# A reordered last block and first slot, and the first expert rows by plain loads with the addition on VectorE

**Profiler page.** How to read it: one execution, slowest core, us unless ns; L and a number is a source line. 1 busy time by engine, 2 the same in 40 slices (tenths; PEclk the granted TensorE clock), 3 DMA queues, 4 the chain that set the end, 5 groups by cost and what they waited for, 6 DMA issues and landing times. The chain is left out here.

```text
span 779.7 us, 11572 instructions
## 1 busy us (share of the span) xinstructions
PE 651.8 (84%) x3397; PEld 302.0 (39%) x3443; DVE 594.9 (76%) x1049; ACT 481.7 (62%) x728; POOL 422.5 (54%) x518
## 2 busy tenths in 40 slices
PE   1699999837998899889989898804799999999997
PEld 0255555413343344333434343302344444444443
DVE  7788888426785777787877777654799999999874
ACT  5388877506965587547743582102578787887863
POOL 3455576334543366545635475444367767677640
PEclk9799999968999999899989899956999999999999
DMA  6466973149755501541152020001000000000001
GB/s 243 122 192 184 279 215 100 59 88 276 196 167 167 208 1 55 189 162 54 55 187 84 28 82 27 1 0 54 0 14 15 27 14 13 27 13 27 14 15 41
DMA packets 23654, 72.05 MB, mean 92 GB/s; under 512 B 3000, under 2 KB 4024, under 8 KB 22968
## 3 DMA queue, kind: packets, MB, share of 16 engines
q1 hardware_dynamic: 18136, 56.27, 22.7%
q0 software_dynamic: 5472, 15.21, 7.4%
HBM read 62.29 MB, written 9.18 MB: 92 GB/s over the span
## 5 line engine op out<-in xcount | busy, mean ns | idle before, releaser
L1097 PE MATMUL s_ps_gu<-s_xt,gu 128*128 128x512 f16 x352 | 137.6, 391 | 14.4 <-DVE s_ps_gu L1226 13.0
L1098 PE MATMUL s_ps_gu<-s_xt,gu 128*128 128x512 f16 x352 | 136.8, 389 | 0.0
L991 ACT ACTIVATE s_ps_gu<-s_ps_gu,gu_ratio 128x512 f32<-128x512 f32 x88 | 58.2, 661 | 31.3 <-PE s_ps_gu L1098 31.3
L1226 DVE TENSOR_TENSOR s_ps_gu<-s_ps_gu,gu_ratio 128x1024 f32<-128x1024 f32 x44 | 54.1, 1231 | 29.8 <-PE s_ps_gu L1098 29.8
L1139 PE MATMUL s_ps_gu<-down_lo,s_hh 128*128 128x512 bf16 x173 | 68.6, 396 | 0.4
L909 POOL CAST s_hh<-s_h 128x512 bf16<-128x512 f32 x44 | 39.0, 885 | 54.1 <-DVE s_h L1234 53.9
L1140 PE MATMUL s_ps_gu<-down_hi,s_hl 128*128 128x512 bf16 x172 | 68.0, 396 | 0.2
L1138 PE MATMUL s_ps_gu<-down_hi,s_hh 128*128 128x512 bf16 x168 | 66.8, 398 | 0.9 <-POOL s_hl L911 0.7
L1740 PE MATMUL s_ps_g<-tern,s_xqt 128*128 128x512 fp8e4 x256 | 66.5, 383 | 1.0 <-ACT s_xqt L1656 0.9
L1740 PE MATMUL s_ps_u<-tern,s_xqt 128*128 128x512 fp8e4 x256 | 66.6, 383 | 0.0
L1097 PEld LDWEIGHTS s_ps_gu<-s_xt,gu 128*128 128x128 bf16 x352 | 34.9, 99 | 80.0 <-DVE s_ps_gu L1226 18.2
(11 more groups left out here) (281 smaller groups left out, 1584.4 us busy)
## 6 DMA issues: line engine op xcount, KB each, us to landing
stage<-staged SPq DMA_DIRECT2D x52, 512.0 KB, 3.8
s_last_slot<-staged SPq DMA_DIRECT2D x12, 512.0 KB, 4.1
tern<-packed SPq DMA_DIRECT2D x11, 512.0 KB
stage<-ctx_t SPq DMA_DIRECT2D x4, 1024.0 KB, 9.9
out<-resid SPq DMA_DIRECT2D x16, 256.0 KB, 2.0
resid<-x SPq DMA_DIRECT2D x3, 1024.0 KB, 12.6
resid<-rows_after_experts POOLq DMA_DIRECT2D x3, 1024.0 KB, 13.8
tern<-packed SPq DMA_DIRECT2D x8, 352.0 KB
```

The costliest lines, as they stand in the source:

```text
L991: act.activation(ps_g[:, f % BANKS, :], ps_g[:, f % BANKS, :], ACT.Copy, scale=core.gu_ratio[:, f, k:k + 1])\
L1097: pe.matmul(bank, core.gu[:, cols], x_hi, start=(k == 0), stop=False, skip_group_check=True)
L1098: return pe.matmul(bank, core.gu[:, cols], x_lo, start=False, stop=True, skip_group_check=True)
L1226: dve.tensor_tensor(ps_gu[:, f % BANKS], ps_gu[:, f % BANKS], ratio, ALU.mult).then_inc(scaled_by_dve, 1)
```

**Starting point.**

| what | value |
|---|---|
| time, median of 3 runs | 779.89 us (779.67 to 780.15) |
| profiled execution: its own time, its span | 781.48 us, 779.7 us |
| busy: PE, DVE, ACT, POOL | 651.8, 594.9, 481.7, 422.5 us |
| mean granted clock of TensorE | 0.941 |
| one context piece in the last block, DVE (L1302, L1304, L1306, L1308) | 0.75, 0.69, 0.69, 1.23 us |
| the same piece, POOL (L932) | 2.34 us |
| statistics of a tile (L1193, L1195) | 0.69, 0.18 us |
| finish of a tile (L1318 to L1328) | 505.24 to 507.63 us for tile 14 |
| centre (POOL L921), reach (DVE L1332) | 1.57, 0.69 us |

**Computes.**

```python
x = x + tanh(g_xattn[0]) * L0_xattn(layernorm(x), token_ids, ctx, ctx, ctx)   # expert e: (silu(x@W.T) * (x@W.T)) @ W.T
x = x + tanh(g_ffn[0])   * L0_ffn(layernorm(x), fp4 gate/up and down)         # silu(gate) * up, down, y / rms(y)
x = x + tanh(g_xattn[1]) * L1_xattn(layernorm(x), ctx)                        # fp8(x) @ fp8(ctx), fp8 scale from the largest entry
x = x + tanh(g_ffn[1])   * L1_ffn(layernorm(x), ternary gate, up, down)       # rows of x rounded to int8
...
def _fp8_quant_dequant(x):
    amax = jnp.max(jnp.abs(x))
    scale = FP8_E4M3_MAX / jnp.maximum(amax, EPS)
    q = jnp.clip(x * scale, -FP8_E4M3_MAX, FP8_E4M3_MAX).astype(jnp.float8_e4m3fn)
    return q.astype(jnp.float32) / scale
```

**Patch.** First slot: GpSimd computes the first guess of the reciprocal root between gathers 1 and 2, and VectorE makes the low part of slot 0 before it splits the fourth context matrix. Start of stage 2: SyncE loads the first four tiles of expert rows into buffers that are free then, and VectorE adds them to the residual. Last block: context pieces 2 and 3 are made in the hidden loop, each in two halves at two values of f; pieces 4 to 7 are made around the finishes of tiles 12 to 14, again in halves; and the last tile is centred by VectorE.

```diff
--- before.py
+++ after.py
@@ -76,8 +76,8 @@
 LARGEST_AT = (0, 3, 5, 6, 7, 8, 9, 10)
 ROUNDS_BELOW = (5, 5, 5)
 BELOW_AT = ((), (5, 7, 9), (5, 7, 9), (1, 3, 5))
-QUANTISED = (((), ()), ((), (0,)), ((), (1,)), ((2,), (3, 4, 5, 6, 7)))
-QUANTISE_AT = ((), (), (), (8,))
+QUANTISED = (((), ()), ((), (0,)), ((), (1,)), ((2, 3), (4, 5, 6, 7)))
+EXPONENT_AT = ((), (), (), (7, 9))
 RING = 4
 XOUTS = 3
 
@@ -316,9 +316,20 @@
             pool.indirect_dma_start(out=rows, out_offset=at, in_=xout[:, s % XOUTS, :], in_offset=None)\
                 .then_inc(scattered[s % XOUTS], 16)
 
+        def guess(s):
+            pool.wait_ge(var_done, s + 1)
+            if s > 0:
+                pool.wait_ge(rs_done, s)
+            pool.tensor_tensor(var_eps[:], mean_var[:, 1:2], core.const[:, 0:1], ALU.add).then_inc(guess_step, 1)
+            pool.wait_ge(guess_step, 2 * s + 1)
+            pool.tensor_tensor(rs_guess[:], var_eps[:], core.neg_half[:, 0:1], ALU.pow).then_inc(guess_step, 1)
+
         pool.wait_ge(sorted_, 1)
-        for s in range(RING):
-            gather(s)
+        gather(0)
+        gather(1)
+        guess(0)
+        gather(2)
+        gather(3)
 
         def low_words(c):
             first, size = WORDS[c]
@@ -333,12 +344,8 @@
                     pool.wait_ge(xn_done, s + 1)
                 low_words(c)
             if (s := slot_of(i, 3)) is not None:
-                pool.wait_ge(var_done, s + 1)
                 if s > 0:
-                    pool.wait_ge(rs_done, s)
-                pool.tensor_tensor(var_eps[:], mean_var[:, 1:2], core.const[:, 0:1], ALU.add).then_inc(guess_step, 1)
-                pool.wait_ge(guess_step, 2 * s + 1)
-                pool.tensor_tensor(rs_guess[:], var_eps[:], core.neg_half[:, 0:1], ALU.pow).then_inc(guess_step, 1)
+                    guess(s)
             if (s := slot_of(i, 6)) is not None and s >= RING:
                 gather(s)
             if (s := slot_of(i, -3)) is not None:
@@ -645,8 +652,8 @@
         statistics(0)
         split_context(2)
         normalise(0)
+        low_part(0)
         split_context(3)
-        low_part(0)
         statistics(1)
         normalise(1)
         for i in STEPS[2:]:
@@ -730,6 +737,7 @@
     first_xn = [m[:, i, :] for m in (h, sg) for i in range(2)]
     first_xh = [hh[:, t, :].bitcast(F16) for t in range(BT)]
     first_xl = [hl[:, t, :] for t in range(BT)]
+    landing = [m[:, i:i + 2, :].rearrange("p a d -> p (a d)").bitcast(F32) for m, i in ((hh, 4), (hh, 6), (hh, 8), (hl, 4))]
     sumsq, ms, rms_guess, rms_work, coef, all_abs = (single[:, i:i + 1] for i in range(6))
     out_stats = sb("s2_out_stats", [P, 6], F32)
     x2_ve, x2_guess, x2_work = (sb(f"s2_x2_{name}", [P, BT], F32) for name in ("ve", "guess", "work"))
@@ -816,6 +824,7 @@
     x_in = sem("x_in")
     first_rows = [sem(f"first_rows{t}") for t in range(BT)]
     rows_in = [None] + [sem(f"rows_in{b}") for b in range(1, BLOCKS)]
+    rows_added = sem("rows_added")
     staged_in = [sem(f"staged_in{i}") for i in range(SLOTS2)]
 
     g_mm, u_mm = sem("g_mm"), sem("u_mm")
@@ -869,6 +878,8 @@
 
     @block.sync
     def _(sp):
+        for t in range(BT):
+            sp.dma_start(landing[t], rows[t * P:(t + 1) * P]).then_inc(first_rows[t], 16)
         sp.wait_ge(first_rows[BT - 1], 16)
         for i, (kind, matrix, p) in enumerate(LOADS):
             if i >= SLOTS2:
@@ -886,9 +897,6 @@
             pool.dma_start(core.resid[:, b * BT:(b + 1) * BT, :],
                            rows[b * BLOCK:(b + 1) * BLOCK].rearrange("(t p) d -> p t d", p=P), accum_op=ALU.add)\
                 .then_inc(rows_in[b], 16)
-
-        for t in range(BT):
-            pool.dma_start(core.resid[:, t, :], rows[t * P:(t + 1) * P], accum_op=ALU.add).then_inc(first_rows[t], 16)
 
         def guess(i, tiles=slice(0, BT)):
             pool.wait_ge(ve_done, i + 1)
@@ -953,22 +961,24 @@
                 hidden(b, f)
                 if b > 0 and f == 1:
                     deviations(b - 1)
-                if f in QUANTISE_AT[b]:
-                    context(QUANTISED[b][0][QUANTISE_AT[b].index(f)])
+                if f - 1 in EXPONENT_AT[b]:
+                    context(QUANTISED[b][0][EXPONENT_AT[b].index(f - 1)])
             if not last:
                 low(b, 0)
                 low(b, 1)
+            if last:
+                context(QUANTISED[b][1][0])
             for t in range(BT - 1):
                 rms(BT * b + t)
+                if last:
+                    context(QUANTISED[b][1][t + 1])
                 centre(BT * b + t)
                 if not last and t < 2:
                     low(b, t + 2)
-                for p in QUANTISED[b][1][t:t + 1]:
-                    context(p)
-        for p in QUANTISED[BLOCKS - 1][1][BT - 1:]:
-            context(p)
+                if not last:
+                    for p in QUANTISED[b][1][t:t + 1]:
+                        context(p)
         rms(NT - 1)
-        centre(NT - 1)
         deviations(BLOCKS - 1)
 
     @block.scalar
@@ -1293,7 +1303,7 @@
             dve.wait_ge(limit_done, n + 3)
             dve.tensor_scalar(core.c_scale[:], core.c_max[:, 0:1], FP8_MAX, None, ALU.mult).then_inc(limit_done, 1)
 
-        def context(p):
+        def context_exponent(p):
 
             piece = landed(dve, ("quantise", CONTEXT, p))
             dve.wait_ge(limit_done, LIMITS[0] + 4)
@@ -1302,10 +1312,17 @@
             dve.tensor_scalar(scaled, piece, core.c_scale[:], FP8_MAX, ALU.mult, ALU.min).then_inc(piece_left, 1)
             dve.wait_ge(piece_left, by_vector["quantise", CONTEXT, p])
             dve.tensor_scalar(magic.bitcast(I32), scaled.bitcast(I32), EXPONENT, None, ALU.bitwise_and).then_inc(quant, 1)
+
+        def context_magic(p):
+
             dve.wait_ge(quant, 3 * p + 1)
             dve.tensor_scalar(magic, magic, FP8_LEAST, FP8_MAGIC, ALU.max, ALU.mult).then_inc(quant, 1)
             dve.wait_ge(quant, 3 * p + 2)
             dve.scalar_tensor_tensor(scaled, scaled, -FP8_MAX, magic, ALU.max, ALU.add).then_inc(quant, 1)
+
+        def context(p):
+            context_exponent(p)
+            context_magic(p)
 
         def mean_square(n):
             dve.wait_ge(sumsq_done, n + 1)
@@ -1334,6 +1351,8 @@
 
         for t in range(BT):
             dve.wait_ge(first_rows[t], 16)
+            dve.tensor_tensor(core.resid[:, t, :], core.resid[:, t, :], landing[t], ALU.add).then_inc(rows_added, 1)
+            dve.wait_ge(rows_added, t + 1)
             token_stats(-1, t)
             if t == BT // 2 - 1:
                 token_variance(BT // 2, FIRST_HALF)
@@ -1373,8 +1392,10 @@
                     token_scale(b + 2)
                 if b == 0 and f in LARGEST_AT:
                     largest_part(LARGEST_AT.index(f))
-                if f in QUANTISE_AT[b]:
-                    context(QUANTISED[b][0][QUANTISE_AT[b].index(f)])
+                if f in EXPONENT_AT[b]:
+                    context_exponent(QUANTISED[b][0][EXPONENT_AT[b].index(f)])
+                if f - 1 in EXPONENT_AT[b]:
+                    context_magic(QUANTISED[b][0][EXPONENT_AT[b].index(f - 1)])
                 if f in BELOW_AT[b]:
                     find_below(b - 1, ROUNDS_BELOW[b - 1] + BELOW_AT[b].index(f))
                 if f - 1 in BELOW_AT[b]:
@@ -1382,12 +1403,23 @@
                 if b == 1 and f == BT:
                     context_scale()
             if last:
-                for t in range(BT):
-                    for p in QUANTISED[b][1][t:t + 1 + t // (BT - 1)]:
-                        context(p)
+                between = QUANTISED[b][1][1:]
+                context(QUANTISED[b][1][0])
+                context_exponent(between[0])
+                for t in range(BT - 1):
                     mean_square(BT * b + t)
+                    context_magic(between[t])
                     finish(BT * b + t)
+                    if t + 1 < len(between):
+                        context_exponent(between[t + 1])
                     reach(BT * b + t)
+                mean_square(NT - 1)
+                finish(NT - 1)
+                dve.wait_ge(out_var_done, NT)
+                dve.wait_ge(reach_done, NT - 1)
+                dve.tensor_scalar(centred[:], core.resid[:, NT - 1, :], core.x2_mean_var[:, NT - 1, 0:1], None, ALU.subtract)\
+                    .then_inc(centred_done, 1)
+                reach(NT - 1)
                 continue
             normalise(b, 0)
             normalise(b, 1)
```

**Effect.** Change in run time: -0.79%.

The changed kernel takes 774.0 us (median of 4 runs, 773.34 to 775.24) against 780.02 us for the kernel before in the same measurement: a ratio of 0.9921 with a 95% interval of 0.9906 to 0.9937, so it is faster by about 6 us. The forecast was 765.0 us with a range of 760.5 to 768.5; the direction was right, but the gain was less than half of the 15 us forecast.

The account below looks back on a forecast made before the run. The prediction took VectorE and GpSimd's buffer handovers at the end of the expert-weight MLP as the largest of three places on the path. Sum: 779.9 - 15 - 2 + 2.2 = 765; predicted 765.0 us, range 760.5 to 768.5.

Parts of the forecast that it names:

- the stage's end: End of the expert-weight MLP (stage 2): last GpSimd operation near 516 us instead of 531.0, 15 us less.
- What bounds this stretch: End of stage 2: TensorE done by 503.5 us, then 27.5 us of VectorE and GpSimd handing over one buffer pair.
- one piece about every 6 us: End of stage 2, kernel before: one quantised piece about every 6 us, the four tiles' finishes queued between.
- The lap of about 7 us: Last block: following both queues with old durations gives laps of about 7 us; TensorE's 7.1 us a tile fits.
- Tile 12: Last block: tile 12 forecast at 488.5 us, ahead of tile 15 at 510.
- Moving piece 3 into the hidden loop: Last block: piece 3 moves, pieces 5 to 7 overlap the finishes of tiles 12 to 14; together 15 us less.
- The first slot: Kernel start: transposed tile ready 3 us earlier, but gathers 2 and 3 queue behind the guess; 2.2 us more.
- The entry to stage 2: Start of stage 2: plain loads land about 4 us earlier, four additions of 0.7 us give part back; 2 us less.
- The strongest way to the other side: Last block: tile 12's late finish starves TensorE, shared buffers stretch laps to 12 us; no gain, 782 us; slower 0.02.

**Why the prediction was right in direction and wrong in size.**

The main cause of the measured outcome is the last block, where the context pieces are woven into the hidden loop and around the finishes. With that part alone the kernel takes 770.5 us and not 780.2, and the stretch from the last hidden value to the end of stage 2 takes 46.4 us and not 53.2. Nearly half of what it could bring (12.2 us in this stretch, with the collision below taken away) is lost because GpSimd blocks VectorE: in the laps of tiles 12, 13 and 14 (a lap is the time from one tile's mean square to the next tile's), an instruction on 128x1 values takes 2.08 us and not 0.22, because it starts under GpSimd's 2.34 us subtraction. In another form, with one tensor input, it takes 0.27 us under the same subtraction, and the kernel 769.0 us instead of 774.0. The forecast put the stage's end at 516 us and it came at 524.6: 5.1 of these 8.6 us are lost in the three laps, and 3.5 ahead of them.

- **What bounds this stretch** was named rightly: VectorE and GpSimd handing over one pair of buffers, with TensorE done at 503.5 us before, and the stage at 531.0. But the forecast read one piece about every 6 us, and that held for pieces 6 and 7 only (511.7 and 517.8 us); pieces 4, 5 and 6 began 10.7 us apart, with a tile's finish between. And TensorE did not stay ahead. Its product for tile 14 waits 7.2 us for the finish of tile 12 (to 497.3 us) and then takes 9.3 us at a mean granted clock of 0.78, where that of tile 15, with no wait ahead of it, takes 7.1 us at 1.00 (2.4 GHz), so TensorE ends at 513.7 us. That is 4.9 us ahead of tile 15's mean square, but only 1.4 us with the coefficient in the other form, so the forecast's laps of 7 us were close to what TensorE allows.
- **The lap of about 7 us was the step that failed.** The forecast followed both queues with the durations of the old kernel. The old kernel showed the coefficient at 0.22 us because there, for tiles 12 to 14, GpSimd took the subtraction of a piece only behind the centring of the tile, while VectorE had only the tile's largest deviation to find and then waited for that subtraction (at 498.5 and 509.3 us, 2.3 us long). The new order puts the last operation of a piece directly ahead of the finish, so the subtraction starts just as the finish does (494.11 and 493.95 us at tile 12). Each lap is 9.1, 9.1 and 8.5 us long, not 7.3, 7.2 and 6.7 us as when the collision is taken away: 5.5 us in three laps, three times what the coefficient waits (2.08 less 0.27 us).
- **Tile 12** was forecast at 488.5 us and its mean came at 492.0, but 1.9 us of that are the later start of the stage, so the step itself missed by 1.6 us. In the hidden loop the halving of the pieces took away 1.2 us of stall and not all of it: the last two steps of the block went from 6.30 and 3.72 to 3.95 and 4.86 us, where the usual step is 3.5, because the first half of piece 3 waits 1.68 us for GpSimd to read piece 2, and the last hidden value stands behind it. Behind the loop VectorE still waits for GpSimd before piece 4 (3.46 us) and before piece 5 (2.56 us), both ahead of tile 12.
- **Moving piece 3 into the hidden loop** is worth little by itself: with it alone the kernel took 777.0 us. Tile 12 is finished 4.6 us later, since piece 4 has to wait for GpSimd's reading of piece 3, and the laps give 6.0 us back at the end. The gain comes when the pieces are also woven into the finishes. Two further gains stand at the last tile: GpSimd's root follows its mean at once and not behind piece 7 (3.07 us before, 0.83 after, from mean to first use), and centring on VectorE lets GpSimd start on the deviations 1.6 us earlier.
- **The first slot** was forecast as 2.2 us lost and lost 2.8 in this trace and 3.5 on average of four traces with the early guess and four without, by the mechanism that was named: gathers 2 and 3 stand behind the guess, the loads of the packed words behind gather 3, and all of stage 1 behind the words. With the guess behind the gathers again the first word operation was at 32.1 us and not at 35.2, and the kernel took 769.0 us. The guess was to end at 19.9 us and ended at 21.8: its first operation, on 128x1 values, took 2.14 us and ended as VectorE's 2.26 us split of the context did (21.16 and 21.10 us). It looks like the same collision with the engines exchanged: behind the gathers, where no split runs over it, the operation took 0.20 us.
- **The entry to stage 2** was forecast as 2 us won. The 4 us by which plain loads were to land earlier stood on no row: VectorE starts its first work on the rows 2.65 us after the first issue, where it was 4.13. From the first issue to the first hidden value the two traces give 1.0 us won. In four traces each, the first matmul of the blocks follows 18.5 to 18.7 us after the first issue with plain loads and 19.1 to 20.7 with adding transfers, so the gain is 0.4 to 2.2 us. With this part undone the kernel took 775.1 us, 1.1 more, which the intervals do not separate from 0. Plain loads land early and evenly, but VectorE then takes 1.5 us or more a tile and sets the pace. The adding transfers vary by 1.6 us between runs.
- **The strongest way to the other side**, laps stretched to 12 us by the shared buffers, pointed at the right place for another reason: laps did stretch, by 1.8 us and not by 5, and by the blocked coefficient and not by the buffers.

The Trainium skill's page "SBUF — State Buffer", section "Who interferes with whom", says that a VectorE instruction with two SBUF inputs contends with a GpSimd instruction that reads SBUF, and calls the pair of ports that the two engines share an exclusive lock. The traces agree, with and without the second tensor: the instruction with two tensor inputs ended at 496.47 us with the subtraction's end at 496.45, and the form with one tensor input took 0.27 us beneath it. The same section of the Trainium skill says that issue order and not the shape of an operation decides who blocks. The traces agree: the instruction that waited had one value a partition, and the subtraction had started 0.28 us ahead of it.

What stays open: runs of the same code differ by up to 2 us in the span up to the end of the third block (the last hidden value of that block at 392.4 us before, and at 390.5 with the last block alone, whose code is the same up to there). A part of the 5 us between the changed kernel and the one with the guess behind the gathers may be this, and so may 1.7 of the 9.7 us that the last block brings alone, as its stretch (6.8 us) and the loop (1.2 us) give only 8.0. Whether the guess could stay early if VectorE's split stood elsewhere was not tried, and neither was the earlier low part of slot 0 by itself.

**What to carry to other kernels.**

When work is reordered so that two engines overlap where they took turns, the old durations are those of instructions that ran without each other: price each new pair of neighbours. Here a 128x1 instruction on VectorE with two tensor inputs lasted until the GpSimd operation above it ended (2.08 us under one of 2.34). Look for lines of code whose instruction takes 0.2 us most of the time and 2 us at its longest, and give them a form with per-partition scalars, or place them before the handover. And ask of an early small step what stands behind it in its queue: a guess moved ahead of two gathers gained 1 us for its reader and cost 2.8 us through loads that waited for the last gather. Ask also how far behind the next engine is: with the collision gone, TensorE ended only 1.4 us ahead of the last tile's mean square.

**What the runs showed of the hardware that was not expected.**

The blocked instruction waits to the other's end, however small it is: 2.08 us for an instruction of 0.22, in each of the three laps, and 2.14 us for GpSimd's operation of 0.2 us under a VectorE operation of 2.26. The ends lie within 0.02 and 0.06 us of each other. A `tensor_scalar` on 128x1 with two per-partition scalars did not wait (0.27 us). Transfers that add into SBUF let the fourth statistics start 8.6 to 10.2 us after their first issue, in four issues of about 0.93 us each on GpSimd, where with four plain loads and four additions on VectorE they started after 8.1 to 8.2 us.
